# Graph network, node stage of layer 0: TensorE projects first in its round, and GpSimd adds x and the lone share

## The chip, the core and the metric

One core of a Trainium2 chip runs the whole kernel. The metric is the device time of one execution in microseconds; the median of three runs is given. TensorE is called PE, VectorE DVE, ScalarE ACT, GpSimd POOL, and SyncE, which issues most transfers, SP.

## The reference

Two layers of a graph network over 100,000 nodes of 128 floats and 50,000 edges sorted by target. Only layer 0 bears on this change:

```
h = relu(layernorm(x))                                  # 100000 x 128
bases = h @ bases_W                                     # 4 bases of 16: 100000 x 64
w = softmax((h @ comb_W + comb_b), over 16 per head)    # 8 heads x (4 bases x 4 aggregators)
aggs = (symmetric sum, mean, max, std) of bases[src] over the edges into each node,
       the symmetric sum with a loop from each node to itself
x = x + sum over bases and aggregators of w * aggs + bias
```

Most of this can be done for a node by itself: the normalisation, the projections, the softmax, the weights that its edges will use, and the part that a node without incoming edges gets (its own bases times its weights, and the standard deviation of nothing, a constant share per head).

## The kernel before

The function `tables` is the node stage of layer 0. It goes over 196 groups of 512 nodes, two groups at a time: 98 pairs. A group is 4 tiles of 128 nodes, so a pair has 8 tiles (`T2`) and two halves (`h`). Each engine has its own list of stages, each stage with a lag in rounds, and `skewed` runs the list round after round: in round t a stage with lag n works on pair t - n. The order within the list is the order on that engine's queue, and semaphores tie the engines together. So what an engine does first in its round matters as much as how long it takes.

For one pair the work goes like this. SP loads `rows`. DVE takes the statistics (L668), sums, means and variances (L696 to L712, out to `lessmean` and `spreads`). POOL makes `scale` by a power (L539) and `shift` (L541). ACT normalises the 8 tiles into `normed` (L626). PE turns four tiles at a time by transposing matmuls (L777) into the one buffer `p_turn`; ACT copies it with a relu into `hT` (`columns`, L635), and only then can PE turn the second half. PE projects (`project`): per half one matmul for the bias (L788), then per tile one for the mix (L791) and one for the bases (L792). DVE takes the maximum of each head of the mix (`highest`, L673) and subtracts it (`shift_down`, L680), per half; ACT takes the exponential (L610); DVE sums (`weight_sums`, L656) and takes the reciprocal (L661); POOL multiplies it in (`pick`, L549 and L557, out to `picked` and `selfs`; `weigh`, L567, out to `weight`). DVE reduces the constant shares to `lone`, 32 numbers per partition and half (L721), and multiplies `selfs` by the bases, still in PSUM, into `prod` (L728, one instruction per tile). ACT copies the bases out (L597) and POOL scales them (L576).

Then the sum is formed. ACT widens `lone` to the 128 channels (`widen`, L617, out to `wide`). PE adds up per tile in PSUM by transposing matmuls with the identity: the row x (L758), the wide share (L759) and the four products (L762), 6 blocks of 128 columns (`add_up`, called for each half as `add_first` and `add_second`). ACT copies the sum with the output bias to `sumT` (L590), PE turns it back (`back`, L748), ACT copies it to `x1` (L604), and SP stores it.

The lags and order of PE before: back 3, add_first 2, turns 0, add_second 2, project 0. So turns and projection work on pair t, which the others take up in round t + 1.

Of the kernel before, what the change touches and what calls it, by code (L numbers as in the profile page):

```python
# [20 lines left out]
ALU = mybir.AluOpType  # L21
ACT = mybir.ActivationFunctionType
# [6 lines left out]
P = 128  # L29
TILES = 4  # L30
GROUP = P * TILES
C = 128
# [6 lines left out]
HEADS0, BASES, AGGS = 8, 4, 4  # L39
D0 = C // HEADS0  # L40
# [11 lines left out]
def after(g, n):  # L52

    return not isinstance(g, int) or g >= n
# [36 lines left out]
def spread(ap, n):  # L91

    return ap.rearrange("p (a o) -> p a o", o=1).to_broadcast([ap.shape[0], ap.shape[1], n])
# [328 lines left out]
def tables(nc, shape, keep, sel, dram, x, bases_W, comb_W, comb_b, bias):  # L422

    N, E, GE, GN = shape
    GM = GN // 2
    T2 = 2 * TILES
    JH = TILES * HEADS0
    with ExitStack() as ctx:
        m = Scope(nc, ctx, "tb")
# [25 lines left out]
        x1 = m.sb("x1", [P, 2, T2, C])  # L455
        selfs = m.sb("selfs", [P, 2, JH, 2, BASES])
        lone = m.sb("lone", [P, 2, JH])
        wide = m.sb("wide", [P, 2, TILES, C])
        prod = m.sb("prod", [P, T2, BASES, C])
        sumT = m.sb("sumT", [P, 2, GROUP])  # L460
        p_turn = m.ps("turn", [P, GROUP])
# [9 lines left out]
        s_moment, s_spread, s_scale, s_shift, s_norm = (m.sem(n) for n in ("moment", "spread", "scale", "shift", "norm"))  # L471
        s_turn, s_hT, s_mix, s_bases, s_top, s_sub, s_exp = (m.sem(n) for n in ("turn", "hT", "mix", "bases", "top", "sub", "exp"))
        s_copy, s_source, s_mixsum, s_inverse, s_picked = (m.sem(n) for n in ("copy", "source", "mixsum", "inverse", "picked"))
        s_weight, s_selfs, s_lone, s_wide, s_prod, s_sum, s_sumT, s_back, s_x1 = (
            m.sem(n) for n in ("weight", "selfs", "lone", "wide", "prod", "sum", "sumT", "back", "x1"))
        s_go = m.sem("go")
        block = m.block()

# [50 lines left out]
        @block.gpsimd  # L529
        def _(pool):  # L530
            pool.memset(half[:, :], -0.5).then_inc(s_consts, 1)
            pool.wait_ge(s_consts, 1)

            def scales(g, slot, turn):
                two = slot % 2
                pool.wait_ge(s_spread, g + 1)
                if after(g, 2):
                    pool.wait_ge(s_norm, 2 * (g - 1))
                pool.tensor_tensor(scale[:, two, :], spreads[:, two, :], half[:, :], ALU.pow).then_inc(s_scale, 1)  # L539
                pool.wait_ge(s_scale, g + 1)  # L540
                pool.tensor_tensor(shift[:, two, :], lessmean[:, two, :], scale[:, two, :], ALU.mult).then_inc(s_shift, 1)  # L541

            def pick(g, slot, turn):
                two = slot % 2
                for h in range(2):
                    pool.wait_ge(s_inverse, 2 * g + h + 1)
                    if after(g, 1):
                        pool.wait_ge(s_weight, 2 * (g - 1) + h + 1)
                    pool.tensor_tensor(picked[:, h, :, :, :],  # L549
                                       inverse[:, h, :].rearrange("p (j h o) -> p j h o", j=TILES, o=1).to_broadcast([P, TILES, HEADS0, SEL]),  # L550
                                       sel[:, bass.ds(2 * g + h, 1), :, :].rearrange("p g j (o q) -> p (g j) o q", o=1).to_broadcast([P, TILES, HEADS0, SEL]),
                                       ALU.mult).then_inc(s_picked, 1)
                for h in range(2):
                    pool.wait_ge(s_picked, 2 * g + h + 1)
                    if after(g, 1):
                        pool.wait_ge(s_prod, T2 * (g - 1) + TILES * (h + 1))
                    pool.tensor_tensor(selfs[:, h, :, :, :],  # L557
                                       mix[:, two, h, :, :].rearrange("p j (i q b) -> p (j i) q b", q=AGGS, b=BASES)[:, :, 1:3, :],
                                       picked[:, h, :, :, 4:6].rearrange("p j i (q o) -> p (j i) q o", o=1).to_broadcast([P, JH, 2, BASES]),
                                       ALU.mult).then_inc(s_selfs, 1)  # L560

            def weigh(g, slot, turn):
                two = slot % 2
                if after(g, 2):
                    pool.wait_ge(s_weighted[two], 16 * (g - two))
                for h in range(2):
                    pool.tensor_tensor(weight[:, two, h * TILES:(h + 1) * TILES, :].rearrange("p j (i q b) -> p (j i) q b", q=AGGS, b=BASES),  # L567
                                       mix[:, two, h, :, :].rearrange("p j (i q b) -> p (j i) q b", q=AGGS, b=BASES),
                                       picked[:, h, :, :, 0:4].rearrange("p j i (q o) -> p (j i) q o", o=1).to_broadcast([P, JH, AGGS, BASES]),
                                       ALU.mult).then_inc(s_weight, 1)  # L570

            def scale_sources(g, slot, turn):
                two = slot % 2
                pool.wait_ge(s_copy, g + 1)
                for h in range(2):
                    pool.tensor_tensor(source[:, two, h * TILES:(h + 1) * TILES, 1, :],  # L576
                                       source[:, two, h * TILES:(h + 1) * TILES, 0, :],
                                       sel[:, bass.ds(2 * g + h, 1), :, 1:2].rearrange("p g j q -> p (g j) q").to_broadcast([P, TILES, BD]),
                                       ALU.mult).then_inc(s_source, 1)

            skewed(pool, GM, (pick, 2), (scales, 0), (weigh, 2), (scale_sources, 1), width=4)

        @block.scalar
        def _(act):
# [24 lines left out]
                    act.wait_ge(s_sub, 2 * g + h + 1)  # L609
                    act.activation(fold(mix[:, two, h, :, :]), fold(mix[:, two, h, :, :]), ACT.Exp).then_inc(s_exp, 1)  # L610

            def widen(g, slot, turn):
                for h in range(2):
                    act.wait_ge(s_lone, 2 * g + h + 1)
                    if after(g, 1):
                        act.wait_ge(s_sum, 2 * (g - 1) + h + 1)
                    act.activation(wide[:, h, :, :].rearrange("p j (i d) -> p (j i) d", i=HEADS0), spread(lone[:, h, :], D0), ACT.Copy).then_inc(s_wide, 1)  # L617

            def normalise(g, slot, turn):
                two = slot % 2  # L620
                act.wait_ge(s_shift, g + 1)
# [13 lines left out]
                    act.activation(hT[:, h, :], p_turn[:, :], ACT.Relu).then_inc(s_hT, 1)  # L635

            act.wait_ge(s_ready, 1)
            skewed(act, GM, (copy_sums, 3), (copy_bases, 1), (put_x1, 3), (exponent, 1), (widen, 2), (normalise, 0), (columns, 0), width=4)

        @block.vector  # L640
        def _(v):
# [73 lines left out]
            def products(g, slot, turn):  # L715
                two = slot % 2
                for h in range(2):
                    v.wait_ge(s_selfs, 2 * g + h + 1)
                    if after(g, 1):
                        v.wait_ge(s_wide, 2 * (g - 1) + h + 1)  # L720
                    v.tensor_reduce(lone[:, h, :], selfs[:, h, :, 1, :], AX_X, ALU.add).then_inc(s_lone, 1)  # L721
                v.wait_ge(s_copy, g + 1)
                for h in range(2):
                    if after(g, 1):
                        v.wait_ge(s_sum, 2 * (g - 1) + h + 1)
                    for j in range(h * TILES, (h + 1) * TILES):
                        i = (j - h * TILES) * HEADS0
                        v.tensor_tensor(prod[:, j, :, :].rearrange("p b (i d) -> p b i d", i=HEADS0),  # L728
                                        selfs[:, h, i:i + HEADS0, 0, :].rearrange("p i (b o) -> p b i o", o=1).to_broadcast([P, BASES, HEADS0, D0]),
                                        p_bases[two][:, j, :].rearrange("p (b o d) -> p b o d", b=BASES, o=1).to_broadcast([P, BASES, HEADS0, D0]),  # L730
                                        ALU.mult).then_inc(s_prod, 1)

            skewed(v, GM, (weight_sums, 2), (statistics, 0), (highest_first, 1), (sums, 0), (shift_first, 1), (means, 0), (highest_second, 1),
                   (variances, 0), (shift_second, 1), (products, 2), width=4)

        @block.tensor
        def _(pe):
            ident = keep["ident"]
# [12 lines left out]
            def add_up(g, slot, h):  # L751
                if after(g, 1):
                    pe.wait_ge(s_sumT, 2 * (g - 1) + h + 1)
                pe.wait_ge(s_wide, 2 * g + h + 1)
                for j in range(TILES):
                    k = h * TILES + j
                    into = p_sum[h][:, j * P:(j + 1) * P]
                    pe.matmul(into, rows[:, slot, k, :], ident[:, :], start=True, stop=False, is_transpose=True)  # L758
                    pe.matmul(into, wide[:, h, j, :], ident[:, :], start=False, stop=False, is_transpose=True)  # L759
                    pe.wait_ge(s_prod, T2 * g + k + 1)  # L760
                    for b in range(BASES):
                        last = pe.matmul(into, prod[:, k, b, :], ident[:, :], start=False, stop=(b == BASES - 1), is_transpose=True)  # L762
                last.then_inc(s_sum, 1)
# [28 lines left out]
                        last = pe.matmul(p_bases[two][:, h * TILES + j, :], hT[:, h, j * P:(j + 1) * P], w_bases[:, :], start=True, stop=True)  # L792
                    last.then_inc(s_mix, 1)

            skewed(pe, GM, (back, 3), (add_first, 2), (turns, 0), (add_second, 2), (project, 0), width=4)


def edges0(nc, shape, keep, dram):
# [1034 lines left out]
```

## Time and profile before

| what | value |
|---|---|
| median of three runs | 7644.93 us (7644.49 to 7649.14) |
| profiled execution | 7640.3 us, span 7639.0 us |
| mean granted clock of PE | 0.84 |
| PE, DVE, ACT, POOL busy | 81%, 81%, 44%, 62% of the span |
| node stage of layer 0 | about 280 to 2050 us |

The busy shares are means over stages that differ. The stage around this change begins where the preparation of the edge lists ends and ends where the edge stage of layer 0 begins. The granted clock is a share of 2.4 GHz: 1.00 is the full clock and 0.50 is 1.2 GHz.

### The profile page before, as it was taken

Reading aid. Unit: us, or ns where it says so; the run is one execution under the profiler, and the core shown is the slowest. Engines: PE = TensorE matmul, PEld = TensorE weight load, DVE = VectorE, ACT = ScalarE, POOL = GpSimd, SP = SyncE. Lnnn points to the kernel's source line nnn. Section 1 sums busy time; section 2 is a strip of 40 time slices with the busy share of each in tenths; the row PEclk is TensorE's granted clock in tenths of the full one; section 3 lists DMA queues with packets and bytes.
Section 4 is the critical chain, followed back from the end, with each engine's and each line's share of the span. In section 5 each row is a group of like instructions: output and inputs, shape, how many; then the busy total and the mean of one; then the engine's idle time right before and its main releaser. Section 6 shows DMA issues by size and latency. Waiting matters only on the chain. (4 is left out here: it accounts for less than half of the span.)

```text
span 7639.0 us, 134269 instructions
## 1 busy us (share of the span) xinstructions
PE 6180.0 (81%) x35036; PEld 4627.2 (61%) x35036; DVE 6153.8 (81%) x19145; ACT 3378.8 (44%) x7355; POOL 4752.0 (62%) x5108
## 2 busy tenths in 40 slices
PE   7677777777788888887677777777599999999999
PEld 3466766766677777777344444444366666666666
DVE  8666666666588888887687888888699999999998
ACT  0255555555422222222344444443266666666665
POOL 0144444444477777777677777777466666666665
PEclk9788888888888888888666666666699999999999
DMA  0144444444433333333111222222122222222221
GB/s 4 64 146 143 151 144 144 151 143 145 158 117 115 118 123 119 121 121 93 48 51 51 56 55 55 57 56 58 45 74 70 74 70 74 73 71 74 70 74 60
DMA packets 564825, 694.75 MB, mean 91 GB/s; under 512 B 124095, under 2 KB 328038, under 8 KB 564714
## 3 DMA queue, kind: packets, MB, share of 16 engines
q1 hardware_dynamic: 483178, 529.13, 21.3%
q0 software_dynamic: 81536, 164.42, 7.3%
q8 instruction: 36, 0.59, 0.0%
q14 instruction: 75, 0.61, 0.0%
HBM read 348.94 MB, written 359.88 MB: 93 GB/s over the span
## 5 line engine op out<-in xcount | busy, mean ns | idle before, releaser
L937 DVE TENSOR_TENSOR e_prod<-e_target,e_ps_aggs 128x2048 f32<-128x2048 f32 x392 | 870.1, 2281 | 290.0 <-PE e_ps_sum L1007 290.0
L1120 POOL DMA_INDIRECT e_rows<-x,index x784 | 777.0, 991 | 240.2 <-issue 239.5
L1007 PE MATMUL e_ps_sum<-ident,e_prod 128*128 128x128 f32 x6272 | 874.6, 303 | 0.0
L1747 PEld LDWEIGHTS n_ps_y<-n_w,n_hidden 128*128 128x128 f32 x6272 | 776.4, 191 | 141.3 <-issue 95.6
L1747 PE MATMUL n_ps_y<-n_w,n_hidden 128*128 128x128 f32 x6272 | 846.1, 281 | 0.0
L1007 PEld LDWEIGHTS e_ps_sum<-ident,e_prod 128*128 128x128 f32 x6272 | 843.6, 161 | 0.0
L1742 PE MATMUL n_ps_hid<-n_x3T,n_w 128*128 128x512 f32 x1568 | 790.1, 606 | 0.2 <-ACT n_x3T L1530 0.2
L1476 POOL TENSOR_TENSOR n_scales<-n_spreads,n_half 128x8 f32<-128x8 f32 x196 | 320.7, 1636 | 658.7 <-DVE n_spreads L1644 658.7
L539 POOL TENSOR_TENSOR tb_scale<-tb_spreads,tb_half 128x8 f32<-128x8 f32 x98 | 160.3, 1636 | 831.1 <-DVE tb_spreads L712 831.1
L673 DVE TENSOR_REDUCE tb_top<-tb_ps_mix 128x32 f32<-128x512 f32 x196 | 135.6, 692 | 643.3 <-PE tb_ps_bases L792 643.3
L762 PE MATMUL tb_ps_sum<-ident,tb_prod 128*128 128x128 f32 x3136 | 595.9, 324 | 0.0
L1548 ACT ACTIVATE n_normed<-n_rectified,n_shift,n_scales 128x128 f32<-128x128 f32 x784 | 323.0, 482 | 504.2 <-POOL n_shift L1478 504.2
L1536 ACT ACTIVATE n_hidden<-n_ps_hid,n_b 128x512 f32<-128x512 f32 x784 | 511.4, 676 | 54.3 <-PE n_ps_hid L1742 54.3
L872 POOL DMA_INDIRECT x<-e_outrow,index x392 | 447.5, 1142 | 125.9 <-issue 119.6
L1139 POOL DMA_INDIRECT attended<-e_outrow,index x392 | 392.3, 1001 | 187.0 <-issue 159.2
L762 PEld LDWEIGHTS tb_ps_sum<-ident,tb_prod 128*128 128x128 f32 x3136 | 483.7, 174 | 0.0
L728 DVE TENSOR_TENSOR tb_prod<-tb_selfs,tb_ps_bases 128x512 f32<-128x512 f32 x784 | 476.5, 680 | 0.0
L857 POOL DMA_INDIRECT e_source<-sources,index x392 | 379.3, 968 | 137.2 <-issue 137.2
L865 POOL DMA_INDIRECT e_target<-targets,index x392 | 375.0, 957 | 119.4 <-issue 119.4
L758 PE MATMUL tb_ps_sum<-ident,tb_rows 128*128 128x128 f32 x784 | 262.6, 335 | 223.8 <-ACT tb_wide L617 223.8
L1154 ACT ACTIVATE e_normed<-e_rectified,e_shift,e_factor 128x128 f32<-128x128 f32 x784 | 312.2, 481 | 250.7 <-POOL e_shift L1129 250.7
L1292 PE MATMUL e_ps_score<-e_qk,e_heads 128*128 128x512 f32 x196 | 201.3, 1130 | 260.5 <-DVE e_qk L1230 260.5
(273 smaller groups left out, 16820.3 us busy)
## 6 DMA issues: line engine op xcount, KB each, us to landing
sources<-tb_source SPq DMA_DIRECT2D x196, 256.0 KB, 2.2
targets<-tb_weight SPq DMA_DIRECT2D x196, 256.0 KB, 2.8
targets<-tb_x SPq DMA_DIRECT2D x196, 256.0 KB, 3.1
x<-tb_x SPq DMA_DIRECT2D x196, 256.0 KB, 3.0
e_same<-same SPq DMA_DIRECT2D x196, 256.0 KB, 3.2
attended<-e_zeros SPq DMA_DIRECT2D x98, 512.0 KB
n_rows<-x SPq DMA_DIRECT2D x196, 256.0 KB, 2.6
n_attended<-attended SPq DMA_DIRECT2D x196, 256.0 KB, 2.9
```

The costliest lines, as they stand in the source:

```text
L728: v.tensor_tensor(prod[:, j, :, :].rearrange("p b (i d) -> p b i d", i=HEADS0), selfs[:, h, i:i + HEADS0, 0, :].rearrange("p i (b o) -> p ...
L762: last = pe.matmul(into, prod[:, k, b, :], ident[:, :], start=False, stop=(b == BASES - 1), is_transpose=True)
L857: pool.indirect_dma_start(source[:, slot, j, :], None, dram["sources"], bass.IndirectOffsetOnAxis(ap=column_of(keep, GE, 0, g, j), axis=0) ...
L865: pool.indirect_dma_start(target[:, slot, j, :], None, dram["targets"], bass.IndirectOffsetOnAxis(ap=column_of(keep, GE, 1, g, j), axis=0) ...
L872: pool.indirect_dma_start(dram["x1"], bass.IndirectOffsetOnAxis(ap=column_of(keep, GE, 2, g, j), axis=0), outrow[:, slot % 2, j, :], None, ...
L937: v.tensor_tensor(prod[:, j, :, :].rearrange("p k (h d) -> p k h d", h=HEADS0), target[:, slot, j, 0:C].rearrange("p (h k o) -> p k h o", ...
L1007: last = pe.matmul(into, prod[:, j, k, :], ident[:, :], start=False, stop=(k == MIX - 1), is_transpose=True)
L1120: pool.indirect_dma_start(rows[:, slot, k, :], None, dram["x1"], bass.IndirectOffsetOnAxis(ap=column_of(keep, GE, k // TILES, g, k % TILES ...
L1139: pool.indirect_dma_start(dram["attended"], bass.IndirectOffsetOnAxis(ap=column_of(keep, GE, 2, g, k), axis=0), outrow[:, slot, k, :], Non ...
L1536: act.activation(hidden[:, k, :], p_hid[k % 2][:, :], ACT.Relu, bias=b1[:, k:k + 1]).then_inc(s_hidden, 1)
L1742: pe.matmul(p_hid[k % 2][:, :], w1[:, k * P:(k + 1) * P], x3T[:, slot % 2, :], start=True, stop=True).then_inc(s_up, 1)
L1747: last = pe.matmul(p_y[slot % 2][:, j, :], hidden[:, k, j * P:(j + 1) * P], w2[:, k, :], start=False, stop=(k == CH - 1 and j == TILES - 1))
```

## The change

PE's list becomes turns 1, project 1, back 3, add_first 2, add_second 2: turns and projection come first in the round, for the pair that the other engines take up in this same round. ACT's `columns` goes to the front with lag 1. DVE's list has statistics ahead of the weight sums, and sums, means and variances each one place earlier. ACT's `widen` goes, and POOL gets `add_lone`, between `scales` and `weigh`: it adds x and the spread `lone` into `base`, one instruction per half. PE adds `base` where it added x and `wide`. Waits on `s_wide` become waits on `s_base`.

```diff
@@ tables @@
-        wide = m.sb("wide", [P, 2, TILES, C])
+        base = m.sb("base", [P, 2, TILES, C])
@@ gpsimd @@
+            def add_lone(g, slot, turn):
+                for h in range(2):
+                    pool.wait_ge(s_lone, 2 * g + h + 1)
+                    if after(g, 1):
+                        pool.wait_ge(s_sum, 2 * (g - 1) + h + 1)
+                    pool.tensor_tensor(base[:, h, :, :].rearrange("p j (i d) -> p (j i) d", i=HEADS0),
+                                       rows[:, slot, h * TILES:(h + 1) * TILES, :].rearrange("p j (i d) -> p (j i) d", i=HEADS0),
+                                       spread(lone[:, h, :], D0), ALU.add).then_inc(s_base, 1)
-            skewed(pool, GM, (pick, 2), (scales, 0), (weigh, 2), (scale_sources, 1), width=4)
+            skewed(pool, GM, (pick, 2), (scales, 0), (add_lone, 2), (weigh, 2), (scale_sources, 1), width=4)
@@ scalar @@
-            def widen(g, slot, turn):
-                for h in range(2):
-                    act.wait_ge(s_lone, 2 * g + h + 1)
-                    if after(g, 1):
-                        act.wait_ge(s_sum, 2 * (g - 1) + h + 1)
-                    act.activation(wide[:, h, :, :].rearrange("p j (i d) -> p (j i) d", i=HEADS0), spread(lone[:, h, :], D0), ACT.Copy).then_inc(s_wide, 1)
-            skewed(act, GM, (copy_sums, 3), (copy_bases, 1), (put_x1, 3), (exponent, 1), (widen, 2), (normalise, 0), (columns, 0), width=4)
+            skewed(act, GM, (columns, 1), (copy_sums, 3), (copy_bases, 1), (put_x1, 3), (exponent, 1), (normalise, 0), width=4)
@@ vector @@
-                        v.wait_ge(s_wide, 2 * (g - 1) + h + 1)
+                        v.wait_ge(s_base, 2 * (g - 1) + h + 1)
-            skewed(v, GM, (weight_sums, 2), (statistics, 0), (highest_first, 1), (sums, 0), (shift_first, 1), (means, 0), (highest_second, 1),
-                   (variances, 0), (shift_second, 1), (products, 2), width=4)
+            skewed(v, GM, (statistics, 0), (weight_sums, 2), (sums, 0), (highest_first, 1), (means, 0), (shift_first, 1), (variances, 0),
+                   (highest_second, 1), (shift_second, 1), (products, 2), width=4)
@@ tensor @@
-                pe.wait_ge(s_wide, 2 * g + h + 1)
+                pe.wait_ge(s_base, 2 * g + h + 1)
-                    pe.matmul(into, rows[:, slot, k, :], ident[:, :], start=True, stop=False, is_transpose=True)
-                    pe.matmul(into, wide[:, h, j, :], ident[:, :], start=False, stop=False, is_transpose=True)
+                    pe.matmul(into, base[:, h, j, :], ident[:, :], start=True, stop=False, is_transpose=True)
-            skewed(pe, GM, (back, 3), (add_first, 2), (turns, 0), (add_second, 2), (project, 0), width=4)
+            skewed(pe, GM, (turns, 1), (project, 1), (back, 3), (add_first, 2), (add_second, 2), width=4)
```

## Rows read from the trace of the kernel before

**Rows 1.** One instruction per pair, by tile: count, duration ns, first and last start.
```profile
L706 DVE TENSOR_SCALAR tb_lessmean<-tb_tmp x98: 158/160/172, 279.2 to 2011.2; 128x8 f32<-128x8 f32 x98
```

**Rows 2.** The stage as one stretch: engines' busy time, clock, DMA share.
```profile
core 0: us, PE busy (x) PEld busy (x) DVE busy (x) ACT busy (x) POOL busy (x), PEclk, DMA share, GB/s
283.60:2033.60 1750.00, 1363.40 (x9492) 1229.85 (x9492) 1106.67 (x3094) 904.02 (x1846) 720.84 (x972) 0.87 0.43 143
```

**Rows 3.** Waits of the stage: who for whom, total, times, longest.
```profile
DVE tb_top L673 <- PE tb_ps_bases L792: 643.3, 196, 9.5
PE tb_ps_sum L758 <- ACT tb_wide L617: 220.1, 96, 2.7
```

**Rows 4.** Timeline of one round and the next turns: start, length, idle before.
```profile
1003.87 0.39 PE L788 MATMUL tb_ps_mix<-tb_b_three,tb_ones 3*128 3x512 bf16 x1
...
1006.22 0.69 DVE L673 TENSOR_REDUCE tb_top<-tb_ps_mix 128x32 f32<-128x512 f32 x1 [5.40 <-PE tb_ps_bases L792]
...
1007.07 0.69 DVE L680 TENSOR_TENSOR tb_mix<-tb_ps_mix,tb_top 128x512 f32<-128x512 f32 x1
...
1009.07 0.16 DVE L712 SCALAR_TENSOR_TENSOR tb_spreads<-tb_tmp 128x8 f32<-128x8 f32 x1
...
1009.39 1.64 POOL L539 TENSOR_TENSOR tb_scale<-tb_spreads,tb_half 128x8 f32<-128x8 f32 x1 [7.87 <-DVE tb_spreads L712]
...
1009.77 0.63 PE L748 MATMUL tb_ps_back<-ident,tb_sumT 128*128 128x128 f32 x4 [0.90 <-ACT tb_x L604]
1009.89 0.47 DVE L721 TENSOR_REDUCE tb_lone<-tb_selfs 128x32 f32<-128x128 f32 x2
1010.27 4.86 DVE L728 TENSOR_TENSOR tb_prod<-tb_selfs,tb_ps_bases 128x512 f32<-128x512 f32 x8
...
1011.27 2.22 POOL L567 TENSOR_TENSOR tb_weight<-tb_mix,tb_picked 128x512 f32<-128x512 f32 x2
1011.97 1.13 ACT L617 ACTIVATE tb_wide<-tb_lone 128x512 f32<-128x512 f32 x2
...
1012.64 0.47 PE L758 MATMUL tb_ps_sum<-ident,tb_rows 128*128 128x128 f32 x1 [2.24 <-ACT tb_wide L617]
...
1013.01 3.18 ACT L626 ACTIVATE tb_normed<-tb_rows,tb_shift,tb_scale 128x128 f32<-128x128 f32 x8
...
1019.59 0.63 PE L777 MATMUL tb_ps_turn<-ident,tb_normed 128*128 128x128 f32 x4 [0.78 <-ACT tb_hT L635]
...
1020.05 0.27 PE L758 MATMUL tb_ps_sum<-ident,tb_rows 128*128 128x128 f32 x1
...
1020.71 0.27 PE L758 MATMUL tb_ps_sum<-ident,tb_rows 128*128 128x128 f32 x1
...
1022.77 0.39 PE L788 MATMUL tb_ps_mix<-tb_b_three,tb_ones 3*128 3x512 bf16 x1
...
1035.87 0.60 PE L777 MATMUL tb_ps_turn<-ident,tb_normed 128*128 128x128 f32 x4
```

**Rows 5.** Durations over the stage: POOL's weigh (mean ns last), DVE's products (min/median/max).
```profile
L567 POOL TENSOR_TENSOR tb_weight<-tb_mix,tb_picked 128x512 f32<-128x512 f32 x194 | 214.8, 1128 | 0.0
L728 DVE TENSOR_TENSOR tb_prod<-tb_selfs,tb_ps_bases x771: 675/680/685, 312.9 to 2033.8; 128x512 f32<-128x512 f32 x193
```

**Rows 6.** Short stretches around falls of the clock, columns as in rows 2.
```profile
1008.40:1011.80 3.40, 1.10 (x9) 0.65 (x7) 3.29 (x8) 2.45 (x5) 2.33 (x3) 1.00 0.00 0
1011.80:1018.60 6.80, 5.96 (x28) 5.83 (x28) 6.50 (x18) 4.39 (x11) 4.61 (x8) 0.50 0.39 133
...
2046.00:2049.40 3.40, 3.40 (x19) 3.40 (x17) 0.33 (x1) 0.00 (x0) 0.00 (x0) 0.50 0.96 316
```

**Rows 7.** The tail of the stage: PE ahead of a fall of the clock.
```profile
2043.51 0.63 PE L748 MATMUL tb_ps_back<-ident,tb_sumT 128*128 128x128 f32 x4 [0.92 <-ACT tb_x L604]
2045.43 0.30 PE L758 MATMUL tb_ps_sum<-ident,tb_rows 128*128 128x128 f32 x1 [1.29 <-ACT tb_wide L617]
```

More of the change, by code:

```diff
@@ L473, in tables @@
         s_copy, s_source, s_mixsum, s_inverse, s_picked = (m.sem(n) for n in ("copy", "source", "mixsum", "inverse", "picked"))
-        s_weight, s_selfs, s_lone, s_wide, s_prod, s_sum, s_sumT, s_back, s_x1 = (
-            m.sem(n) for n in ("weight", "selfs", "lone", "wide", "prod", "sum", "sumT", "back", "x1"))
+        s_weight, s_selfs, s_lone, s_base, s_prod, s_sum, s_sumT, s_back, s_x1 = (
+            m.sem(n) for n in ("weight", "selfs", "lone", "base", "prod", "sum", "sumT", "back", "x1"))
         s_go = m.sem("go")
```

## The prediction

> **What bounds the kernel now.** I read the page first, to find the stage that the change touches, and then only views of that stage. The tile view of lessmean [rows 1] gives the beat: one such instruction per pair of groups, 98 of them, the first at 279.2 and the last at 2011.2 us. So a round of the node stage takes (2011.2 - 279.2) / 97 = 17.86 us, and the change can only touch these 97 rounds, 1732 us of 7639. Over the stage PE is busy 1363 of 1750 us and VectorE (DVE) 1107 [rows 2]: nobody is full, so a loop of waits sets the round, not an engine. The list of waits [rows 3] names it: DVE waits 643 us for the projection (3.3 a time, twice a round), and PE waits 220 us for widen, 2.3 a time.
>
> The timeline of one round [rows 4] shows the loop. Times below count from the bias matmul that opens a projection (1003.87), which I call b. DVE's first maximum starts at b+2.35; its second, 0.69 long, is done just ahead of spreads at b+5.20, so the second half is projected by about b+4.5. Lone starts at b+6.02 and the products at b+6.40, the last of the eight done at b+11.26. ScalarE (ACT) is held by the copies to x1 and the exponentials and comes to widen at b+8.10; PE starts its sums at b+8.77. Then follow 24 blocks of additions, the first turns, a wait of 0.78 for the column copy, the second turns, the other 24 blocks, and the next projection at 1022.77. In this round the first 24 additions run at half clock: the 28 matmuls of that stretch take 5.96 us, 0.213 each [rows 6], against 0.109 (1020.05 to 1020.71 is 0.66 for six).
>
> At full clock the same loop would be: 8.77 to the sums; 4 tiles x 0.66 = 2.62; turns to turns 1.38 (four at full clock are 0.60, as at 1035.87, and the wait is 0.78); turns to sums 0.46; sums to bias 2.72. That is 15.95 us. The mean round is 17.86, so the half clock costs 1.91 a round today. The granted clock bears it out: 0.87 over the stage [rows 2] means 0.26 of the time at half clock, 4.6 us a round, of which PE works some four fifths.
>
> **The change, part by part.** *One block less.* Per tile PE issues 5 transposing additions instead of 6. At 0.109 us each the eight tiles lose 0.87 us of PE work on the loop at full clock.
>
> *POOL adds x and the lone share.* No row of before shows this add itself. The nearest is POOL's weigh, the same 128x512 floats with one spread operand: 1.128 us [rows 5]. It can't be much less, as the operands are as large; half of it, 0.56, is a safe lower bound, and the power, 1.64, POOL's dearest row [rows 4], the upper. I take 1.13; every tenth that it is off moves PE's start, and so the round, by a tenth, until at the low end the products take over (below). Lone's first half is ready about b+6.3; the handoff from DVE to POOL is 0.16 in the row of the power (1009.07 + 0.16 to 1009.39). So the first base is ready at b+7.6 and PE starts at about b+7.7, against b+8.77: 1.07 us earlier, and ACT's widen (1.13 a round) is gone from the loop. Two conditions: POOL must be free at b+6.4. Its power waits for spreads. Variances now stand ahead of the second maximum, so spreads come after the first subtraction (1007.07 + 0.69), about b+3.95, and POOL is through power and shift 2.20 later (1009.07 to weigh at 1011.27), b+6.2. That just fits; in the old place it would have been b+7.4 and held the add. POOL is busy 721 of 1750 us [rows 2], 7.4 a round; with 2.26 for the adds 9.6: no bound. Weigh and sources are queued behind the add and so 2.3 us later; what waits for them is stores with a round to spare and the picks of the next round, and these wait anyway for DVE's reciprocals at the end of DVE's round.
>
> *The order.* PE now does turns, project, back, sums. What lies between the last sum and the next bias is 0.60 + 0.60 + handoffs = 1.38, then 0.46, then 0.17 of issue: 2.0 us. Before, the same wait for the column copy stood in the middle; it is neither gained nor lost, but the second half's additions now come ahead of it and run beside the products. The turns must find normed ready: with widen gone, ACT normalises from b+8.10, 3.18 long, done near b+11.3; turns come at b+12.1, and their first half needs only half of it. The first column copy now heads ACT's round, ahead of the sum copies, which back needs only at b+4.4. DVE is busy 1107 of 1750 us, 11.3 a round; from its first maximum at b+2.35, with a pause of at most 0.6 between the halves, that is all done by b+14.3, and the next maximum can't start before a round plus 2.35, b+16.4. Picks follow the reciprocals on POOL and lone wants them at a round plus 6.02, b+20 at the earliest. All this is hidden; the thinnest cover is normalisation's, 0.8: were it late by more, each tenth would be a tenth of a round.
>
> *The sum.* PE at b+7.7 has 8 tiles of 5 x 0.109 = 0.545, so it ends at b+12.1; the last product is at b+11.26, so its last tile could not end before b+11.8. PE and DVE are thus nearly even. Plus 2.0 for turns and bias: 14.07 us at full clock, against 15.95. The transfers: the stage's DMA share is 0.43 [rows 2], and at the shorter round it would be about 0.43 x 17.86 / 15.9 = 0.48; loads are asked for a round ahead. I put nothing down for them.
>
> *The clock.* Each round of before has the same picture [rows 6]: PE is busy 1.10 of the 3.4 us ahead of 1011.8, and then the granted clock is 0.50 for 6.8 us, with full clock again after work without a break. The waits ahead of the fall were 0.90 and 2.24 us. In the new round they would be 0.90 (the x1 copy, unchanged) and 1.1. Is that short enough? The tail of the stage shows just this pair: waits of 0.92 and 1.29, and the clock is 0.50 from 2046.0 for 3.4 us [rows 6, 7]. So I keep the fall. Its price in the new order: at half clock a tile takes 5 x 0.213 = 1.07 instead of 0.545, so a stretch of 3.4 us that lies in the sums costs 3.4 x 0.5 = 1.7, and one of 6.8 that starts a little ahead of them about 2.8. Both kinds occur in the rows, the mean is 4.6 us a round, and the new sums are no better and no worse a place for them. I take the 1.9 of today, with 0 and 4.2 (8 x 0.53, all eight tiles at half clock) as ends. The rule of the Trainium skill (TensorE: Matmul & The Clock Gate, section HAM oscillation) is that a wait which comes back in every pass of a loop re-throttles PE each time and the cost is paid per pass. By it the gain would be 97 x 1.9; without it 97 x 3.8. The tail of the stage stands with the rule.
>
> New round 14.07 + 1.9 = 15.97; gain 17.86 - 15.97 = 1.89, x 97 = 183 us. Against the profiled execution's own 7640.3 (span 7639.0) that is 7457; the median of the runs is 7644.9, 4.6 more, so about 7460.
>
> **The rivals.** (a) *The clock stays full.* The two waits add to 2.0 instead of 3.1 us, and PE is otherwise fed. Round 14.07, gain 3.79 x 97 = 368: 7277. For it: two waits become one short one; against it: the tail [rows 7]. Partial forms lie between.
>
> (b) *The long stretch in every round, or a dearer POOL add.* Cost 2.8 rather than 1.9: round 16.87, gain 96: 7549. The add at 1.64 alone costs 0.5 a round, 50 us: 7510.
>
> (c) *The other side: PE does not get its full clock back within the sums.* The sums are now paced by the products and the add, so PE works with small holes where it used to work without a break. If half clock then lasts through the turns and the projection too, the path's PE work, 4.4 (sums) + 1.0 (turns) + 4.5 (projection) = 9.9 us, counts twice: round 24.0, loss 6.1 x 97 = 592: 8237. It decides from 3.79 us of doubled work; all eight tiles alone are 4.2, which gives 18.27 and 7685, slower. Against it: at half clock a tile of 1.07 is slower than the products' 0.61, so PE has no holes exactly when it is slow, and after unbroken work of that kind the rows always show it full again.
>
> (d) *DVE and POOL hold each other.* Were the products held while POOL adds, they would end 2.26 later, PE at b+14.1, and round and clock together 17.9: 7645, no change. Against it: 771 products lie between 675 and 685 ns, though weigh runs beside them [rows 4, 5]. The Trainium skill (SBUF — State Buffer, section SBUF: two separate sides) makes it an exclusive lock of a shared port pair, but only for a DVE instruction with two SBUF inputs or in a two-port mode; the products take one operand from PSUM. By the rule the price is nought, as by the row.
>
> **How the numbers follow.** Forecast (round 15.4 to 16.5, 7410 to 7515) 0.58; (a) with its partial forms 0.17; (b) 0.13; (c) 0.07; (d) 0.05. 0.2%, 15 us, is about what this kernel's measurement can tell from no change. Faster is the first three, 0.88; same is most of (d), 0.04; slower is (c) and the rest of (d), 0.08. The range reaches nearly to (a) in full and, above, past (b) with the longer stretch: 7285 to 7565; outside lie the best of (a), (c), (d) and (b) with both its parts.
>
> **What would show it.** Lessmean's beat near 15.95 us. PE's wait ahead of its first sum about 1.1 instead of 2.2, now for base; the add about 1.13 us on POOL; DVE's wait for the first half falling from 5.4 or more to about 2.5 to 3.5; 40 instead of 48 additions a round; products still 680 ns; the clock still at 0.50 for a stretch in most rounds. A mean clock near 1.0 shows (a), one below 0.75 shows (c). A turn that waits for normed, or a POOL add that starts well after b+6.5, would break the sum itself.

## The result, and the profile after

The changed kernel takes 7279.2 us (median of four runs, 7269.9 to 7282.2) against 7644.7 beside it: ratio 0.9522, 95% interval 0.951 to 0.9534, 365 us faster. The forecast was 7460 with a range of 7285 to 7565, and the measured time lies below it. It is within 3 us of the 7277 of rival (a), though not wholly for (a)'s reason. One of the four executions of e11 below took 7625 us at a mean granted clock of 0.70, where the others had 0.85; it has no trace, its cause is open, and e11's time below is the median of the other three.

Lessmean's beat, the view of [rows 1], for the changed kernel:

```profile
L708 DVE TENSOR_SCALAR tb_lessmean<-tb_tmp x98: 160/161/171, 279.7 to 1651.5; 128x8 f32<-128x8 f32 x98
```

A round is (1651.5 - 279.7) / 97 = 14.14 us instead of 17.86. That is 360 us; the span fell by 358 (7639.0 to 7280.9). So the whole gain lies in these rounds. The stage in one stretch, as [rows 2], and its waits, as [rows 3]:

```profile
283.60:1683.60 1400.00, 1130.19 (x8796) 999.75 (x8797) 1136.97 (x3111) 797.53 (x1661) 929.90 (x1174) 0.97 0.55 181
```

```profile
DVE tb_top L675 <- PE tb_ps_bases L793: 255.9, 196, 9.2
...
PE tb_ps_sum L760 <- POOL tb_base L577: 100.8, 98, 2.8
```

The clock column is the line to see: 0.97 instead of 0.87. PE's wait ahead of its sums is 1.0 a time instead of 2.3, DVE's for the projection 1.3 instead of 3.3. One round of the timeline, which answers to [rows 4], with b = 999.66:

```profile
999.66 0.39 PE L789 MATMUL tb_ps_mix<-tb_b_three,tb_ones 3*128 3x512 bf16 x1
...
1002.01 0.69 DVE L675 TENSOR_REDUCE tb_top<-tb_ps_mix 128x32 f32<-128x512 f32 x1 [1.31 <-PE tb_ps_bases L793]
...
1003.36 0.16 DVE L714 SCALAR_TENSOR_TENSOR tb_spreads<-tb_tmp 128x8 f32<-128x8 f32 x1
...
1003.68 1.65 POOL L539 TENSOR_TENSOR tb_scale<-tb_spreads,tb_half 128x8 f32<-128x8 f32 x1 [1.29 <-DVE tb_spreads L714]
...
1004.25 0.69 DVE L675 TENSOR_REDUCE tb_top<-tb_ps_mix 128x32 f32<-128x512 f32 x1 [0.73 <-PE tb_ps_bases L793]
...
1005.56 0.63 PE L750 MATMUL tb_ps_back<-ident,tb_sumT 128*128 128x128 f32 x4 [0.90 <-ACT tb_x L613]
1005.59 0.47 DVE L723 TENSOR_REDUCE tb_lone<-tb_selfs 128x32 f32<-128x128 f32 x2
1005.94 2.08 POOL L577 TENSOR_TENSOR tb_base<-tb_rows,tb_lone 128x512 f32<-128x512 f32 x2 [0.33 <-DVE tb_lone L723]
1005.97 4.86 DVE L730 TENSOR_TENSOR tb_prod<-tb_selfs,tb_ps_bases 128x512 f32<-128x512 f32 x8
...
1007.14 0.30 PE L760 MATMUL tb_ps_sum<-ident,tb_base 128*128 128x128 f32 x1 [0.96 <-POOL tb_base L577]
...
1007.76 3.17 ACT L628 ACTIVATE tb_normed<-tb_rows,tb_shift,tb_scale 128x128 f32<-128x128 f32 x8
...
1011.56 0.60 PE L778 MATMUL tb_ps_turn<-ident,tb_normed 128*128 128x128 f32 x4
...
1013.03 0.63 PE L778 MATMUL tb_ps_turn<-ident,tb_normed 128*128 128x128 f32 x4 [0.87 <-ACT tb_hT L637]
...
1013.59 0.38 PE L789 MATMUL tb_ps_mix<-tb_b_three,tb_ones 3*128 3x512 bf16 x1
```

POOL is free 0.33 us before lone comes. The sums start at b+7.48, take 4.42 us, and the next bias is 2.03 behind them: 13.93 us in this round, with PE at full clock throughout. DVE's waits for the projection are 1.31 and 0.73 here, where the prediction looked for 2.5 to 3.5 ahead of the first half and at most 0.6 between the halves; DVE still has time to spare. The durations by line, as [rows 5]:

```profile
L567 POOL TENSOR_TENSOR tb_weight<-tb_mix,tb_picked 128x512 f32<-128x512 f32 x196 | 218.0, 1133 | 0.0
L577 POOL TENSOR_TENSOR tb_base<-tb_rows,tb_lone 128x512 f32<-128x512 f32 x196 | 203.2, 1058 | 39.1 <-DVE tb_lone L723 39.1
```

Now the clock, as [rows 6]. First the 3.4 us ahead of 1022.0, where the clock does not fall, then those ahead of 1035.9, where it does, and the half-clock stretch that follows:

```profile
1018.60:1022.00 3.40, 1.55 (x12) 1.37 (x13) 3.37 (x8) 2.59 (x6) 3.00 (x5) 1.00 0.66 210
1032.50:1035.90 3.40, 1.52 (x12) 1.34 (x13) 3.28 (x8) 2.59 (x6) 3.00 (x5) 1.00 0.65 208
1035.90:1039.30 3.40, 3.40 (x18) 3.40 (x17) 3.40 (x9) 2.82 (x8) 3.32 (x4) 0.51 0.00 0
```

PE did the same in both. It waited 0.9 us for the x1 copy in both, and then 0.95 and 1.04 us for base, as the first sums of the two rounds show:

```profile
1021.08 0.30 PE L760 MATMUL tb_ps_sum<-ident,tb_base 128*128 128x128 f32 x1 [0.95 <-POOL tb_base L577]
...
1035.01 0.30 PE L760 MATMUL tb_ps_sum<-ident,tb_base 128*128 128x128 f32 x1 [1.04 <-POOL tb_base L577]
```

From start to start of lessmean 82 of the 97 rounds take 13.8 to 13.9 us and 12 take 15.5 to 15.6; the other three are the filling of the pipeline. The 12 are those with a fall, seven or eight rounds apart. The 0.09 us between the two waits is not what picks them: over the stage the wait for base is 0.95 to 1.04 ahead of the 12 falls and 0.95 to 1.05 in the rounds without one. What the 12 share is their place in time: each fall starts 0.8 to 1.0 us behind the first sum, and from one fall to the next it is 99 or 113 us. In the kernel before no full round is under 17.4, and about a quarter are 18.9.

### The profile page after: what moved, and what is told of

Its sections match the earlier page's. It is cut to its first block and busy times, and to the rows that moved or that the text cites. A ratio compares the mean times of both kernels' runs of the same rounds, so it can differ in the third digit from the quotient of the medians.

```text
span 7280.9 us, 132657 instructions
## 1 busy us (share of the span) xinstructions
PE 5933.1 (81%) x34252; PEld 4382.3 (60%) x34252; DVE 6175.9 (85%) x19145; ACT 3266.3 (45%) x7159; POOL 4955.6 (68%) x5304
## 5 line engine op out<-in xcount | busy, mean ns | idle before, releaser
L763 PE MATMUL tb_ps_sum<-ident,tb_prod 128*128 128x128 f32 x3136 | 460.6, 283 | 0.0
L763 PEld LDWEIGHTS tb_ps_sum<-ident,tb_prod 128*128 128x128 f32 x3136 | 382.8, 147 | 0.1
L792 PE MATMUL tb_ps_mix<-tb_w_mix,tb_hT 128*128 128x128 f32 x1568 | 359.3, 311 | 0.0
L1743 PEld LDWEIGHTS n_ps_hid<-n_x3T,n_w 128*128 128x128 f32 x1568 | 251.7, 190 | 138.6 <-issue 137.9
```

Of the source, the lines that this page charges most:

```text
L1743: pe.matmul(p_hid[k % 2][:, :], w1[:, k * P:(k + 1) * P], x3T[:, slot % 2, :], start=True, stop=True).then_inc(s_up, 1)
```

## The experiments

Each kernel was timed against the kernel before on the same chip. In the table, "waits" are PE's two waits ahead of its sums (for the x1 copy inside back, and for wide or base); "with a fall" counts rounds of the longer kind from lessmean's starts, to within two or three; the full-clock round is that of the other rounds, to 0.05 us.

| kernel | waits, us | full-clock round | mean round | with a fall | time, us | ratio (95%) |
|---|---|---|---|---|---|---|
| before | 0.9 + 2.3 | - | 17.86 | all | 7644.7 | 1 |
| changed | 0.9 + 1.0 | 13.85 | 14.14 | 12 of 97 | 7279.2 | 0.9522 (0.951 to 0.9534) |
| e1 before, filled | 0.9 + 0 | 16.05 | 16.08 | 0 | 7471.2 | 0.9771 (0.9755 to 0.9787) |
| e2 orders only | 0.9 + 2.3 | - | 17.87 | all | 7652.1 | 1.0001 (0.9992 to 1.0011) |
| e3 POOL's add only | 0.9 + 2.1 | 14.95 | 16.11 | 70 | 7479.8 | 0.9784 (0.9768 to 0.98) |
| e4 changed, filled | 0.9 + 0 | 13.85 | 13.86 | 0 | 7254.1 | 0.9484 (0.9468 to 0.95) |
| e5 base late | 0.9 + 2.8 | - | 17.01 | all | 7561.1 | 0.9894 (0.9878 to 0.9911) |
| e6 variances late | 0.9 + 2.1 | 15.0 | 16.25 | 72 | 7484.2 | 0.9791 (0.9775 to 0.9808) |
| e8 before, x1 wait filled | 0 + 2.3 | 16.05 | 17.03 | 61 | 7563.0 | 0.9899 (0.9883 to 0.9916) |
| e9 base half late | 0.9 + 1.5 | 14.45 | 15.19 | 43 | 7377.4 | 0.9653 (0.9637 to 0.9669) |
| e12 POOL's add, variances early | 0.9 + 1.0 | 14.65 | 14.98 | 36 | 7356.9 | 0.9627 (0.9611 to 0.9643) |
| e7 lone early | 0.9 + 0 | 13.4 | 13.41 | 0 | 7207.2 | 0.9434 (0.9419 to 0.945) |
| e10 products split | 0.9 + 0 | 13.0 | 13.01 | 0 | 7166.2 | 0.9379 (0.9364 to 0.9395) |
| e11 products first | 0.9 + 0 | 13.55 | 13.81 | 4 | 7241.1 | 0.947 (0.9451 to 0.9489) |

### Filling the wait

e1, on the kernel before, and e4, on the changed one (8 instead of 20). The transposes write into the sum buffer, which the first real addition then overwrites; they compute nothing.

```diff
@@ add_up @@
+                if h == 0:
+                    for j in range(20):
+                        pe.matmul(p_sum[0][:, (j % TILES) * P:(j % TILES + 1) * P], rows[:, slot, j % T2, :], ident[:, :], start=True, stop=True, is_transpose=True)
                 pe.wait_ge(s_wide, 2 * g + h + 1)
```

> The kernel before, with 20 transposes of no use (2.2 us at full clock) put into the wait of 2.24 us that PE has ahead of its first sum in each round. Theory 1: the half clock of before comes from its two waits and costs 1.9 us a round; PE stays near full clock (mean over the stage 0.95 or more) and the round is about 16.0 us: 7460 us. Theory 2: the half clock of before is mostly hidden beside DVE's products, the gain of the change is work and order: within 40 us of 7645.

> The changed kernel with 8 transposes of no use (0.87 us) put into the wait of 0.96 us ahead of the first sum. Theory 1: the falls that are left, 12 in 97 rounds at 1.6 us, go: 7255 to 7262. Theory 2: they come from the other waits (x1 copy, column copy) and stay: 7279, or a few us more.

The stage of e1 and then of e4, columns as in [rows 2]:

```profile
279.40:1838.90 1559.50, 1375.13 (x11281) 1244.34 (x11282) 1095.56 (x3079) 883.57 (x1827) 713.62 (x960) 0.99 0.49 160
```

```profile
279.60:1623.80 1344.20, 1169.66 (x9373) 1037.53 (x9374) 1114.78 (x3077) 784.85 (x1637) 912.14 (x1150) 0.99 0.56 184
```

Theory 1 both times, e4 by a microsecond more than its range. 20 more matmuls a round in e1, and 179 us less time: the half clock of the kernel before cost 17.86 - 16.08 = 1.78 us a round, where the prediction had 1.91. In the changed kernel it cost 14.14 - 13.86 = 0.28; the 12 falls alone are 12 x 1.65 / 97 = 0.20 of that.

### Taking the change apart

e2 keeps every new order and leaves the arithmetic of before: ACT widens (`(exponent, 1), (widen, 2), (normalise, 0)`), PE adds x and the wide share.

> The changed kernel's orders on all engines, but x and the wide share stay two blocks of PE and ACT widens, after the exponentials. Theory 1: the order by itself keeps 8.8 us from bias to first sum and 48 additions, a full-clock round of 16.0 us, and with waits of 0.9 and 2.3 the clock falls in nearly every round: 17.5 to 18.0 us, 7610 to 7660. Theory 2: it is the order (turns and projection together) that keeps PE at full clock: 16.0 us a round, 7465.

No change at all, 1.0001: theory 1. e3 is the other half, the new add with all the old orders; only PE's list is shown, ACT's and DVE's go back likewise.

```diff
@@ changed kernel, back to the old order on PE, ACT and DVE @@
-            skewed(pe, GM, (turns, 1), (project, 1), (back, 3), (add_first, 2), (add_second, 2), width=4)
+            skewed(pe, GM, (back, 3), (add_first, 2), (turns, 0), (add_second, 2), (project, 0), width=4)
```

> The orders of before on PE, ACT and DVE, with POOL adding x and the lone share and one block less on PE. POOL's power ends at about b+7.4 in this order, so the first base comes no earlier than widen did. Theory 1: only the 0.87 us of one block is won, the waits stay 0.9 and about 2.1 and the clock falls in nearly every round: 16.8 to 17.0 us, 7545 to 7560. Theory 2: one block less is enough to keep the clock: 15.0 us, 7370.

Between the two theories. The full-clock round is the 15.0 of theory 2, but some 70 of 97 rounds have a fall: neither none nor nearly all. e6 is the changed kernel with one stage of DVE put back.

```diff
-            ... (means, 0), (shift_first, 1), (variances, 0), (highest_second, 1), ...
+            ... (means, 0), (shift_first, 1), (highest_second, 1), (variances, 0), ...
```

> The changed kernel with DVE's variances back behind the second maximum. POOL's power, and the add behind it, come about 1.2 us later; PE's waits become 0.9 and about 2.1; full-clock round 15.1. Theory 1: the clock falls in most rounds: 16.4 to 16.8 us, 7500 to 7540. Theory 2: it stays: 15.1, 7375. If POOL's place in time is no condition at all: 7279.

That one stage is worth 205 us here: 7484 against 7279, a little less than theory 1 asked, and e6 is where e3 is. PE waits 2.1 us for base, because POOL's power is in the way: lone is ready before the power ends, and the add starts only behind it.

```profile
PE tb_ps_sum L760 <- POOL tb_base L577: 201.4, 95, 3.9
```

```profile
1011.37 1.65 POOL L539 TENSOR_TENSOR tb_scale<-tb_spreads,tb_half 128x8 f32<-128x8 f32 x1 [3.92 <-DVE tb_spreads L714]
...
1011.87 0.47 DVE L723 TENSOR_REDUCE tb_lone<-tb_selfs 128x32 f32<-128x128 f32 x2
...
1013.26 2.08 POOL L577 TENSOR_TENSOR tb_base<-tb_rows,tb_lone 128x512 f32<-128x512 f32 x2
```

So is the order of PE and ACT of any use? e12 is e3 with that one stage of DVE moved forward.

```diff
@@ e3 @@
-            ... (means, 0), (highest_second, 1), (variances, 0), ...
+            ... (means, 0), (variances, 0), (highest_second, 1), ...
```

> The kernel of e3 (all orders of before, POOL adds, one block less) with one stage of DVE moved: variances ahead of the second maximum. PE, ACT and the rest of DVE keep the old order. Theory 1: the moved variances free POOL for the add, and that is all that the new orders gave; the wait ahead of the sums is 1.0, the clock falls in about one round of eight, 14.1 us a round: 7270 to 7295. Theory 2: the new order of PE and ACT (turns and projection together) also matters: 7350 or more.

My theory 1 fell: 7357, not 7270 to 7295. The timeline of PE and ACT in e12:

```profile
1002.82 3.18 ACT L628 ACTIVATE tb_normed<-tb_rows,tb_shift,tb_scale 128x128 f32<-128x128 f32 x8
...
1004.51 0.66 PE L778 MATMUL tb_ps_turn<-ident,tb_normed 128*128 128x128 f32 x4
...
1005.90 0.58 ACT L637 ACTIVATE tb_hT<-tb_ps_turn 128x512 f32<-128x512 f32 x1
1006.62 0.63 PE L778 MATMUL tb_ps_turn<-ident,tb_normed 128*128 128x128 f32 x4 [1.45 <-ACT tb_hT L637]
```

In the old order the turns come after the first half's sums, and now that these start early, ACT is still normalising. The copy to hT has to wait for it, and PE waits 1.45 instead of 0.87. The new order puts the other half's sums in front of the turns. From e12 to the changed kernel the full-clock round is 0.8 us shorter, 0.6 of which is this wait, and the time 78 us. The two kernels differ in DVE's statistics, sums and means as well, one place each; no run moves these by themselves.

### How often the clock falls

The theories differed on what decides: the order of the work, or the waits, and then their length. e5 puts POOL's add behind weigh (`(scales, 0), (weigh, 2), (add_lone, 2)`), e9 puts one more POOL multiplication ahead of it.

> The changed kernel with POOL's add behind weigh: base comes about 1.9 us later, PE's waits become 0.9 and about 2.9. At full clock the round is 15.8 us. Theory 1 (the length of the waits decides): the clock falls in nearly every round, 1.6 us each: 17.4 us, about 7610. Theory 2 (the order keeps the clock): 15.8 us, 7440 to 7460.

> The changed kernel with one more POOL multiplication of 128x192 floats (0.5 us) ahead of its add, output unused. PE's wait ahead of the sums goes from 1.0 to 1.5 us; full-clock round 14.35. Theory 1 (the share of rounds in which the clock falls grows step by step with the wait: one in eight at 1.0, three in four at 2.1): a quarter to a half of the rounds, 14.7 to 15.2 us, 7330 to 7385. Theory 2 (a threshold between 2.1 and 2.3, and little below it): 14.4 to 14.6, 7305 to 7325.

```diff
@@ add_lone, e9 @@
                     pool.wait_ge(s_lone, 2 * g + h + 1)
+                    if h == 0:
+                        pool.tensor_tensor(idle[:, :], fold(rows[:, slot, 0:2, :])[:, 0:192], fold(rows[:, slot, 2:4, :])[:, 0:192], ALU.mult)
```

The stages of e5 and of e9:

```profile
279.20:1929.60 1650.40, 1215.36 (x8613) 1087.32 (x8614) 1115.28 (x3077) 784.50 (x1637) 904.85 (x1150) 0.89 0.46 151
```

```profile
279.20:1752.60 1473.40, 1155.00 (x8614) 1026.72 (x8614) 1115.36 (x3078) 784.42 (x1637) 962.32 (x1245) 0.94 0.51 168
```

e5: every round is 17.0 to 17.1, and the falls are back in every round, under the new order, 3.4 us of half clock each (the stage's 0.89 also has the end of a long half-clock stretch at its start). Its time is 7561, below the 7610 expected. If its full-clock round is the 15.8 that was expected, a fall costs 1.2 to 1.3 there and not 1.6; no round of e5 is without a fall, so this is not shown. e9: 43 of 97 rounds are 16.0 to 16.2, the others 14.4 to 14.5. Its full-clock round is as expected; a half wait more brought more than three times the falls. e8 asks whether the shorter wait counts too: the kernel before, with 8 transposes between the halves of back.

```diff
@@ back @@
                     last.then_inc(s_back, 1)
+                    if h == 0:
+                        for j in range(8):
+                            pe.matmul(p_sum[0][:, (j % TILES) * P:(j % TILES + 1) * P], ident[:, :], ident[:, :], start=True, stop=True, is_transpose=True)
```

> The kernel before, with 8 transposes of no use (0.87 us) in the other wait, that of 0.90 us for the x1 copy inside back. The wait of about 2.2 us ahead of the sums stays. Theory 1: the two waits count together, so with one filled the clock falls in fewer rounds than all of them, one to three quarters: mean round 16.5 to 17.5 us, 7515 to 7610. Theory 2: only the longer wait counts: the clock falls in every round as before, 7640 to 7650.

It does: with the wait for widen left as it was, over a third of the rounds are now without a fall.

```profile
PE tb_ps_sum L761 <- ACT tb_wide L617: 217.8, 95, 2.7
```

### A faster kernel

The remaining wait for base can go by work that DVE has anyway. DVE idles 0.73 us ahead of its second maximum, and lone doesn't need the projection. e7 moves it there and POOL's add ahead of POOL's power; e10 moves the first half's products too; e11 moves all products and lets ACT normalise ahead of its exponentials.

```diff
@@ DVE: e7, e10, e11 @@
+            ... (variances, 0), (lones, 2), (highest_second, 1), (shift_second, 1), (products, 2)
+            ... (variances, 0), (lones, 2), (products_first, 2), (highest_second, 1), (shift_second, 1), (products_second, 2)
+            ... (variances, 0), (lones, 2), (products_first, 2), (products_second, 2), (highest_second, 1), (shift_second, 1)
@@ POOL, all three @@
+            skewed(pool, GM, (pick, 2), (add_lone, 2), (scales, 0), (weigh, 2), (scale_sources, 1), width=4)
@@ ACT, e11 @@
+            ... (put_x1, 3), (normalise, 0), (exponent, 1)
```

> The changed kernel with DVE's lone reduction ahead of the second maximum, in DVE's idle 0.73 us, and POOL's add ahead of its power. Base is ready before PE has turned back, so PE's wait ahead of the sums goes; PE's sums are then paced by the products, which start 0.4 us earlier. Theory 1: round about 13.4 us and no fall of the clock: 7210. Theory 2: power and shift, now 2 us later on POOL, make the normalisation late for the turns: no gain, 7279 or more.

> The kernel with lone early, and the first half's products too ahead of DVE's second maximum. Products end about 0.2 us earlier and PE is paced by its own sums: round 13.2 us, 7190, if DVE's products end the loop in lone early. If PE's order (project, back with its wait, sums, turns) already ends it: 13.4, 7207.

> All products ahead of the second maximum, and ACT normalises ahead of its exponentials. The products end at about b+9.3, so PE's sums run from the end of back, b+6.5 to b+10.9, without waiting: round 12.9 us, 7155 to 7165. If instead the later subtraction delays the exponentials and with them DVE's weight sums or the next turns: 13.4 or more, 7207 or more.

e7 met its 7210 (7207.2). e10 gave 7166, better than the 7190 that was expected, and is the fastest kernel of the study, 478 us under the kernel before and 113 under the changed one. e11 missed its 7155 to 7165 and came out on the other branch, 7207 or more, with the turns late: ACT waits for POOL's shift (1.3 a time), then come the exponentials, and only then the column copy, for which PE waits 1.7 a time. It also has four falls again, of 13.7 us each, though PE does not wait ahead of its sums.

```profile
PE tb_ps_turn L786 <- ACT tb_hT L637: 163.9, 97, 3.5
...
ACT tb_normed L628 <- POOL tb_shift L541: 121.1, 92, 26.7
```

## Why the prediction was wrong

**One block less: right.** The 0.87 and a start of the sums 0.24 us sooner (b+8.53 in e3, b+8.77 before) make e3's full-clock round, 14.95 against e1's 16.05.

**POOL's add: right, a little high.** 1.06 us for 1.13; PE started its sums at b+7.48 for b+7.7. The condition that was named, that POOL must be through its power by b+6.4, held: POOL was through at b+5.95. Without it 205 us are lost (e6).

**The order: right.** The normalisation had the thinnest cover in the account, and e12 shows that cover gone. One reading in it is off without harm: 1.38 is the first turns of 0.60 and the wait of 0.78, as in the loop of before, and not 0.60 twice with handoffs. The cover of DVE was sized a little too large, as the waits above show.

**The full-clock sum: right.** 14.07 forecast, 13.85 to 13.93 measured; what is too much lies in the start of the sums.

**The clock: this step failed.** "So I keep the fall" and "I take the 1.9 of today": in the changed kernel the half clock costs 0.28 us a round. The price of one fall was right, 15.5 - 13.85 = 1.7 where the prediction had 1.7 for 3.4 us (and in the kernel before 18.9 - 16.05 = 2.8 for 6.8 us); how often it falls was wrong, 12 rounds in 97 instead of all. (The 4.6 us of half clock a round that the prediction took from the mean clock also holds the half-clock stretch in which the stage begins; the later stretches of 3.4 and 6.8 us make 4.2 a round.) (1.9 - 0.28) x 97 is 157 of the 181 us by which the time came out lower; the sum's 0.2 a round is most of the rest. The error was to read a share from one example: the tail [rows 7] has a fall behind waits of 0.92 and 1.29, and I took it to mean a fall in every round with such waits. Its 1.29 lies between the 1.0 of the changed kernel and the 1.5 of e9, where 12 and 43 of 97 rounds have a fall: one example could have shown either. The stretches shown above have nearly the same waits and PE work, and one is followed by a fall and one isn't. Nor is there one length at which it starts: with the first wait at 0.9, a second wait of 0, 1.0, 1.5, 2.1 and 2.3 us gave falls in 0, 12, 43, about 71 and all of 97 rounds. In e12, whose turns wait longer too, it was 36 at 1.0, so the wait ahead of the sums does not set the share alone. So the change passed down a slope, and the prediction put it at the top.

The rule of the Trainium skill that was weighed (TensorE: Matmul & The Clock Gate, section HAM oscillation), a re-throttle in every pass of a loop with a recurring wait, is told there of a loop that waits about 3 to 5 us for a DMA in each pass, which the prediction did not say. Here each single wait is shorter, 2.8 us at most. The trace shows a fall in every pass where the two waits add to 3.2 us or more (kernel before, e2, e5); at 1.9 us it was one pass in eight.

The 360 us of the rounds, by e1 and e4: 1.78 a round of half clock that the kernel before paid, and 2.22 of shorter full-clock round (16.08 to 13.86), less 0.28 of half clock still paid, times 97. The 365 us of the time by parts, from the ratios: POOL's add with its block 165 (e3), variances ahead of the maximum 120 more (e12), the rest of the new orders, PE's and ACT's above all, 80 more. They don't add freely: the orders alone are worth nothing (e2), and the variances are worth 205 when they are taken out of the changed kernel (e6).

**The rivals.** (a) had 0.17 and its time, 7277, was met, in part by luck: the clock did not stay full. With no fall at all the changed kernel takes 7254 (e4); what 12 falls cost and what (a) had too much in its full-clock sum are about the same, 0.2 to 0.3 a round. The case was a partial form of (a). (b) and (c) did not occur. (d) did not: products were 675/682/689 ns beside POOL's adds. Which of the rounds that are alike has the fall does not go by its waits; the even distances point to its place in time. How the share follows from the waits and the length of the round is not worked out here.

## What to carry to other kernels

Price a loop once at full clock and once with PE's half clock, and treat the second as a share of passes between none and all, not as yes or no: shorten one wait and the share moves. A few useless matmuls in a wait show in one run what the half clock costs, and here they paid for themselves even in the kernel before. When work moves to a queue that already has a long instruction in it, look at what releases that instruction: one small DVE stage moved by one place was worth 120 us added to e3 and 205 us taken from the changed kernel, out of 365.

## What the runs showed of the hardware

DVE's small sums over `stats` take 0.17 us, but in the new order some fall together with POOL's pick. Two rounds of the changed kernel, one with and one without:

```profile
1000.15 0.99 POOL L549 TENSOR_TENSOR tb_picked<-tb_inverse,sel 128x192 f32<-128x192 f32 x2 [2.64 <-DVE tb_inverse L663]
1000.20 0.50 DVE L700 SCALAR_TENSOR_TENSOR tb_tmp<-tb_stats 128x8 f32<-128x8 f32 x1
...
1014.05 0.17 DVE L700 SCALAR_TENSOR_TENSOR tb_tmp<-tb_stats 128x8 f32<-128x8 f32 x1
1014.11 0.99 POOL L549 TENSOR_TENSOR tb_picked<-tb_inverse,sel 128x192 f32<-128x192 f32 x2 [2.75 <-DVE tb_inverse L663]
```

The DVE instruction that starts 0.05 us after POOL's takes 0.50, about as long as one pick (0.52); the one that starts first takes 0.17. Over the stage it goes from 157 to 508 ns: whenever it starts 0.04 to 0.05 us behind a pick it takes 0.49 to 0.51, and otherwise 0.18 at most. It reads two operands from SBUF, and this is what the Trainium skill says of such a pair (SBUF — State Buffer, section SBUF: two separate sides): whichever starts first holds the shared ports for its whole length. It costs nothing here, as DVE has time to spare at that point. The products, with one operand in PSUM, kept their 682 ns.
